# A graph layer on one core: one fp32 product per tile for the message sums and the sums of squares

## The diff under test

The one-hots and the messages of a tile now lie side by side in one buffer `mo` (32 one-hot columns, 96 of message, one of ones), three deep. Per tile one fp32 product takes the messages and the ones (97 columns) as the stationary side and one-hots and messages (128 columns) as the moving side; the four tiles add up in PSUM. Columns 0 to 31 of the result are the window's sums; columns 32 to 127 are the messages' products with each other, whose diagonal is the sum of squares. VectorE adds both parts from PSUM, the second to `msum` (96 x 96), and once at the end multiplies `msum` with the identity. The copies of the diagonal blocks, the fold, the squares and their accumulation are gone. The PSUM banks are dealt out anew (edge products and message sums one bank each, early counts two pairs), the early one-hots get four buffers, the early tiles are spread differently over the eleven steps of their group, and the order of the operations within a step changes on TensorE, ScalarE and VectorE.

```diff
-        msg = sb("msg", [P, 2, SUP, C + 1])
+        mo = sb("mo", [P, MB, SUP, W + C + 1])        # MB = 3
...
-        oh = sb("oh", [P, 4, SUP, W])
...
+        msum = acc[0:C, 0:1, :].rearrange("p t c -> p (t c)")
...
         def ps_r(k):
-            return bank[k % 2][0:C, :]
+            return bank[0][0:C, :]
         def ps_m(k):
-            return bank[2 + k % 2][:, 0:SUP * C].rearrange("p (t c) -> p t c", t=SUP)
+            return bank[1 + k % 2][:, 0:SUP * C].rearrange("p (t c) -> p t c", t=SUP)
         def ps_s(k):
-            return bank[4 + k % 2][:, 0:SUP * (C + 1)]
-        def ps_f(k):
-            return bank[2 + k % 2][0:C + 1, SUP * C:SUP * C + W]
+            return bank[3][0:C + 1, 0:W + C]
+        def ps_e(n):
+            return psum[:, (4 + n % 2 * 2) * 512:(6 + n % 2 * 2) * 512].rearrange("p (b f) -> p b f", b=2)[:, :, 0:HB]
...
         def gather(g, i, k):
...
-                if t == 3 and n >= 8:
-                    g.wait_ge(f_mm.sem, f_mm.at(n - 7))
...
         def edge_product(pe, i, k):
...
-            pe.wait_ge(r_ok.sem, r_ok.at(MT * i + k - 2))
+            pe.wait_ge(r_ok.sem, r_ok.at(MT * i + k - 1))
...
         def message_relu(act, i, k):
...
-            act.wait_ge(s_mm.sem, s_mm.at(MT * i + k - 2))
-            act.wait_ge(m_sq.sem, m_sq.at(MT * i + k - 2))
-            act.activation(msg[:, k % 2, :, 0:C], pre[:, k % 2, :, :], ACT.Relu).then_inc(m_ok.sem, 1)
-        def square(act, i, k):
...
-            act.activation(sq[:, k % 2, :, :], msg[:, k % 2, :, 0:C], ACT.Square).then_inc(m_sq.sem, 1)
-        def accumulate(dve, i, k):
...
-            dve.tensor_tensor(acc[:, :, :], acc[:, :, :], sq[:, k % 2, :, :], ALU.add).then_inc(m_acc.sem, 1)
+            act.wait_ge(s_mm.sem, s_mm.at(MT * i + k - MB))
+            act.activation(mo[:, k % MB, :, W:W + C], pre[:, k % 2, :, :], ACT.Relu).then_inc(m_ok.sem, 1)
...
         def sum_edges(pe, i, k):
...
-            pe.wait_ge(d_ok.sem, d_ok.at(MT * i + k - 2))
-            pe.matmul(ps_s(k), oh[:, k % 4, :, :].rearrange("p t w -> p (t w)"),
-                      msg[:, k % 2, :, :].rearrange("p t c -> p (t c)"), start=True, stop=True).then_inc(s_mm.sem, 1)
-        def keep_blocks(act, i, k):
...
-        def fold_blocks(pe, i, k):
...
+            pe.wait_ge(s_add.sem, s_add.at(MT * i + k - 1))
...
+            for t in range(SUP):
+                ins = pe.matmul(ps_s(k), mo[:, k % MB, t, W:W + C + 1], mo[:, k % MB, t, 0:W + C],
+                                start=(t == 0), stop=(t == SUP - 1))
+            ins.then_inc(s_mm.sem, 1)
         def add_window(dve, i, k):
...
-            dve.wait_ge(f_mm.sem, f_mm.at(MT * i + k))
-            dve.wait_ge(m_mm.sem, m_mm.at(last_message(MT * i + k + 4)))
+            dve.wait_ge(s_mm.sem, s_mm.at(MT * i + k))
...
-            dve.tensor_tensor(cols, cols, ps_f(k), ALU.add).then_inc(s_add.sem, 1)
+            dve.tensor_tensor(cols, cols, ps_s(k)[:, 0:W], ALU.add)
+            dve.tensor_tensor(msum, msum, ps_s(k)[0:C, W:W + C], ALU.add).then_inc(s_add.sem, 1)
...
-            j = 2 * m + second
+            j = GT * m // EARLY + place
...
         def early_counts(pe, k, second):
...
-            if n:
-                pe.wait_ge(n_ok, n)
+            if n >= 2:
+                pe.wait_ge(n_ok, n - 1)
...
 # TensorE, one step
-                        edge_product(pe, i, k)
                         early_counts(pe, MT * i + k, 0)
-                        fold_blocks(pe, *msgs.earlier(i, k, 6))
                         message_product(pe, *msgs.earlier(i, k, 2))
                         early_counts(pe, MT * i + k, 1)
+                        edge_product(pe, i, k)
                         sum_edges(pe, *msgs.earlier(i, k, 4))
+                        for place in range(2, PER_STEP):
+                            early_counts(pe, MT * i + k, place)
...
 # ScalarE, one step
-                        early_keep(act, MT * i + k - 1, 1)
+                        for place in range(1, PER_STEP):
+                            early_keep(act, MT * i + k - 1, place)
+                            if place == 1:
+                                edge_relu(act, *msgs.earlier(i, k, 1))
                         early_store(act, MT * i + k - 1)
-                        edge_relu(act, *msgs.earlier(i, k, 1))
                         message_relu(act, *msgs.earlier(i, k, 3))
                         early_keep(act, MT * i + k, 0)
-                        square(act, *msgs.earlier(i, k, 3))
-                        keep_blocks(act, *msgs.earlier(i, k, 5))
...
 # VectorE, one step
+                        add_window(dve, *msgs.earlier(i, k, 5))
                         add_gathered(dve, *msgs.earlier(i, k, 2))
                         onehot_T(dve, i, k)
                         window_rows(dve, i, k)
                         early_keys(dve, MT * i + k + 1)
                         early_onehots(dve, MT * i + k + 1, 0)
-                        accumulate(dve, *msgs.earlier(i, k, 3))
                         early_peak(dve, MT * i + k - 2)
                         early_onehots(dve, MT * i + k + 1, 1)
-                        add_window(dve, *msgs.earlier(i, k, 6))
-                        onehot(dve, *msgs.earlier(i, k, 1))
+                        onehot(dve, *msgs.earlier(i, k, 2))
+                        for place in range(2, PER_STEP):
+                            early_onehots(dve, MT * i + k + 1, place)
...
+                    dve.tensor_tensor(msum, msum, ident[0:C, 0:C], ALU.mult).then_inc(q_acc, 1)
...
         def tiles_of(c):                                # a later stage
-            return range(TK0 + c * KP, min(TK0 + (c + 1) * KP, TK))
+            return range(TK0 + (TK - TK0) * c // NCH, TK0 + (TK - TK0) * (c + 1) // NCH)
```

More of the change, by code:

```diff
@@ L43 @@
 NEARLY = 72
+PER_STEP = -(-GT // EARLY)
+MB = 3
 STREAMS = 3
@@ L206, in gnn_kernel @@
         pre = sb("pre", [P, 2, SUP, C])
-        msg = sb("msg", [P, 2, SUP, C + 1])
+        mo = sb("mo", [P, MB, SUP, W + C + 1])
+        mo_flat = mo[:, :, :, :].rearrange("p b t f -> p (b t f)")
+        oh = mo_flat[:, 0:4 * SUP * W].rearrange("p (b t w) -> p b t w", b=4, t=SUP)
+        msg = mo_flat[:, 4 * SUP * W:4 * SUP * W + 2 * SUP * (C + 1)].rearrange("p (b t f) -> p b t f", b=2, t=SUP)
         sq = sb("sq", [P, 2, SUP, C])
         acc = sb("acc", [P, SUP, C])
-        oh = sb("oh", [P, 4, SUP, W])
         wide_rows = sb("wide_rows", [P, 2, SUP, H])
@@ L374, in _ @@
                 g.memset(eps[:, :], EPS).then_inc(c_pool, 1)
-                g.memset(msg[:, :, :, C:C + 1], 1.0).then_inc(c_pool, 1)
+                g.memset(low_max[:, :], 0.0).then_inc(c_pool, 1)
                 g.memset(acc[:, 2:SUP, :], 0.0).then_inc(c_pool, 1)
@@ L378, in _ @@
                 g.memset(limits[:, :], 0.0).then_inc(c_pool, 1)
-                g.memset(low_max[:, :], 0.0)
                 g.memset(rep_g, 1.0).then_inc(c_pool, 1)
@@ L920, in gnn_kernel @@
         m_ok = signal("m_ok", 2)
-        m_sq = signal("m_sq", 2)
-        m_acc = signal("m_acc", 2)
         s_mm = signal("s_mm", 4)
-        d_ok = signal("d_ok", 2)
-        f_mm = signal("f_mm", 2)
         s_add = signal("s_add", 2)
[L927 to L930, removed]
+        one_ok = sem("one_ok")
+        q_acc = sem("q_acc")
+        X1 = 2 * ES + 2 * C
+        msum = acc[0:C, 0:1, :].rearrange("p t c -> p (t c)")
         HI = N // P + 1
@@ L934, in gnn_kernel @@
         NE = d.NE
-        X1 = X0 + W + 2 * (C + 1)
         X2 = X1 + (NE * GT + 1) // 2
         X3 = X2 + 2 * HI * P // 4
-        X4 = X3 + KW
-        X5 = X4 + P
+        X5 = X3 + KW
         rel_e = x_flat[:, X1:X2].bitcast(BF16)[:, 0:NE * GT].rearrange("p (n j) -> p n j", j=GT)
@@ L942, in gnn_kernel, with key_e @@
         stage_rows = x_flat[:, X2:X3].bitcast(BF16).rearrange("p (b f) -> p b f", b=2)
-        iota_e = x_flat[:, X3:X4]
-        key_e = x_flat[:, X3:X4].bitcast(BF16).rearrange("p (b f) -> p b f", b=2)
-        low_e = x_flat[:, X4:X5].bitcast(BF16).rearrange("p (b f) -> p b f", b=2)
+        iota_e = x_flat[:, X3:X5]
+        key_homes = [x_flat[:, X3:X5], sq[:, :, :, :].rearrange("p b t c -> p (b t c)")[:, 0:KW]]
+        low_e = wide_rows[:, :, :, :].rearrange("p b t c -> p (b t c)").bitcast(BF16).rearrange("p (b f) -> p b f", b=4)
+        def key_e(n):
+            return key_homes[n % 4 // 2].bitcast(BF16)[:, n % 2 * KW:(n % 2 + 1) * KW]
         iota_ke = x_flat[:, X5:X5 + HB].bitcast(F16)
@@ L978, in ps_r @@
         def ps_r(k):
-            return bank[k % 2][0:C, :]
+            return bank[0][0:C, :]
         def ps_m(k):
-            return bank[2 + k % 2][:, 0:SUP * C].rearrange("p (t c) -> p t c", t=SUP)
+            return bank[1 + k % 2][:, 0:SUP * C].rearrange("p (t c) -> p t c", t=SUP)
         def ps_s(k):
-            return bank[4 + k % 2][:, 0:SUP * (C + 1)]
-        def ps_f(k):
-            return bank[2 + k % 2][0:C + 1, SUP * C:SUP * C + W]
-        def last_message(k):
```

(101 more changed lines are left out.)

## What the kernel has to compute

```python
node_feat = _mlp(h, W_node, ...)
edge_feat = _mlp(edge_attr, W_edge, ...)          # 4 numbers per edge -> 96
row, col = edge_index
message = jnp.concatenate([h[row], h[col], edge_feat], axis=1)
message = _mlp(message, W_msg, ...)               # relu(m @ W + b), then normalised over all edges
agg = segment_sum(message, col, num_segments=n)
x = x + agg + node_feat
```

## Baseline

| what | value |
|---|---|
| median of 3 runs | 5586.94 us (5581.58 to 5589.83) |
| the profiled execution's own time | 5578.88 us |
| its span | 5577.2 us |
| busy over the span: PE, DVE, ACT, POOL | 79%, 70%, 76%, 71% |
| stretch 735 to 4160 us (messages, most of it): PE, DVE, ACT, POOL busy | 2559.85, 2429.49, 2890.83, 2588.60 of 3425 us |
| granted TensorE clock in that stretch | 0.86 |

### Its profile

How to read it: one execution, slowest core, us unless ns; L and a number is a source line. 1 busy time by engine, 2 the same in 40 slices (tenths; PEclk the granted TensorE clock), 3 DMA queues, 4 the chain that set the end, 5 groups by cost and what they waited for, 6 DMA issues and landing times. The chain is left out here.

```text
span 5577.2 us, 120252 instructions
## 1 busy us (share of the span) xinstructions
PE 4397.2 (79%) x31200; PEld 2921.9 (52%) x31200; DVE 3919.5 (70%) x12541; ACT 4248.7 (76%) x10444; POOL 3939.3 (71%) x4070
## 2 busy tenths in 40 slices
PE   6787847777777777777777777777777989999988
PEld 5321114544445544545554454454555767777877
DVE  3699957777777777777777777777775656666665
ACT  3587848888888888888888888888886346666664
POOL 3777766777777777777777777777776456766763
PEclk7555558888888888888888888889887579999998
DMA  4644423333333333333333333333333133333433
GB/s 144 217 138 132 138 84 105 110 108 110 98 109 107 110 108 108 109 108 110 108 108 109 108 109 108 110 108 108 109 109 99 40 110 129 129 129 124 134 129 124
DMA packets 362642, 640.67 MB, mean 115 GB/s; under 512 B 155252, under 2 KB 227460, under 8 KB 352500
## 3 DMA queue, kind: packets, MB, share of 16 engines
q1 hardware_dynamic: 206652, 317.61, 17.5%
q0 software_dynamic: 125872, 170.41, 12.9%
q10 hardware_dynamic: 29448, 144.96, 7.0%
HBM read 459.24 MB, written 173.28 MB: 113 GB/s over the span
## 5 line engine op out<-in xcount | busy, mean ns | idle before, releaser
L1010 POOL DMA_INDIRECT gbuf<-a_tab,src_i x2672 | 2619.2, 980 | 831.5 <-issue 707.8
L1237 ACT ACTIVATE x_all<-psum 128x588 fp8e4<-128x588 f32 x1512 | 1050.1, 694 | 394.2 <-PE psum L1223 376.0
L1223 PE MATMUL psum<-x_all 128*128 128x294 bf16 x3024 | 713.2, 322 | 792.5 <-DVE x_all L1212 530.4
L1110 DVE TENSOR_TENSOR pre<-psum,gbuf 128x384 f32<-128x384 f32 x806 | 449.4, 558 | 913.3 <-PE psum L1097 586.5
L1097 PE MATMUL psum<-rhs,lhs 128*128 128x96 f32 x6448 | 1045.2, 314 | 0.0
L1097 PEld LDWEIGHTS psum<-rhs,lhs 128*128 128x128 f32 x6448 | 927.0, 221 | 1.8
L2020 POOL DMA_INDIRECT sq<-t_tab,src_i x704 | 693.0, 984 | 304.7 <-PE psum L2076 169.6
L1223 PEld LDWEIGHTS psum<-x_all 128*128 128x128 bf16 x3024 | 227.1, 106 | 1093.1 <-DVE x_all L1212 977.1
L1151 ACT ACTIVATE x_all<-psum 32x97 f32<-32x97 f32 x3224 | 770.2, 239 | 29.7 <-PE psum L1141 1.0
L1141 PE MATMUL psum<-msg,oh 128*128 128x388 f32 x1612 | 785.3, 574 | 0.0
L643 POOL DMA_INDIRECT gbuf<-a_tab,src_i x536 | 510.5, 952 | 225.1 <-issue 162.2
(11 more groups left out here) (260 smaller groups left out, 7142.2 us busy)
## 6 DMA issues: line engine op xcount, KB each, us to landing
adj_tab<-x_all ACTq DMA_DIRECT2D x72, 1568.0 KB
gbuf<-a_tab,src_i POOLq DMA_INDIRECT x3224
x_all<-dst_row SPq DMA_DIRECT2D x806, 64.0 KB
nf<-adj_tab SPq DMA_DIRECT2D x36, 896.0 KB
x_all<-attr_parts SPq DMA_DIRECT2D x403, 72.0 KB
x_all<-adj_tab SPq DMA_DIRECT2D x36, 800.0 KB
x_all<-attr_parts ACTq DMA_DIRECT2D x795, 36.0 KB
gbuf<-adj_tab SPq DMA_DIRECT2D x36, 768.0 KB
```

The lines of the kernel that those rows point to most:

```text
L1010: g.indirect_dma_start(gbuf[:, k % 4, t, :], None, a_tab[:, :], bass.IndirectOffsetOnAxis(ap=src_i[:, first + t:first + t + 1], axis=0)).t ...
L1223: ins = pe.matmul(bank[6 + b][:, 0:HB], low_e[:, n % 2, :], key_e[:, n % 2, b * HB:(b + 1) * HB], start=True, stop=True)
L1237: act.activation(stage[:, e % 2, :, j * SLOT:(j + 1) * SLOT].rearrange("p (b h) s -> p b h s", b=2), counts.rearrange("p b (h s) -> p b h ...
```

## On the chip

About level: a run takes 0.17% less time than it did.

The changed kernel takes 5580.48 us (median of 20 runs, 5571.48 to 5595.95), the kernel before 5589.12 us (20 runs, 5581.58 to 5601.84): ratio 0.9983, 95% interval 0.9976 to 0.9991. That is 8.6 us less by the medians and 0.17% by the ratio: faster, and by little. The profiled execution has a span of 5570.2 us at a granted clock of 0.81.

A forecast was written before the change was run, and what follows sets the result against it. GpSimd's 2672 gathers, about 3430 us with issue, were taken to set the pace. Shorter gathers (10 to 20 us) and a shorter drain (a few) were summed as 5587 - 9 = 5578 us, between 5545 and 5620.

The forecast's parts named there:

- The gathers set the pace, and their number and issue stay.: GpSimd in the message loop: 2672 gathers at 980 + 305 = 1285 ns each cost about 3430 us, whatever other engines do.
- The work taken from the other engines lies off the path.: Per loop step, ScalarE loses 1.47 us and VectorE's accumulation 0.56 us; none of it lies on the path.
- TensorE's new products: TensorE per step: eight passes of 128 columns take about 1.7 us, replacing 1.22 us, half a microsecond more.
- the new add on VectorE: VectorE per step: a 96 x 96 add, estimated at 0.25 us, where the 0.56 us accumulation goes.
- A tenth to a fifth of the gathers' excess: Gather length on GpSimd: of 96 us excess over the median, 10 to 20 us go with VectorE's accumulation.
- The sum: 9 us off.: Whole kernel: 5587 - 9 = 5578 us, from shorter gathers and the shorter drain.
- The drain behind the last gather: End of the loop, after the last gather: a shorter drain gives a few us more.
- Strongest way to slower: TensorE's longer step holds back gathers: 0.1 us in each of 806 steps, about 5665 us; chance of slower 0.21.

The follow-up runs named there:

- the two-input compare of the keys: Changed kernel with both early one-hots made by tensor_tensor against the broadcast key instead of tensor_scalar: 5842.88 us, ratio 1.0469 to the kernel before.

## Looking back

### Why the prediction was right in the pace of the gathers and wrong in one term

The main cause of the small outcome: the message loop runs at the pace at which GpSimd issues its 2672 gathers, 976 ns of work and 305 ns of issue each, without a gap. The change took a third of ScalarE's work in the loop (2582.6 to 1756.8 us between 1000 and 4000 us) and a tenth of VectorE's (2154.6 to 1945.8), and none of that was being waited for. With two of the four gathers of a step left out, the kernel before took 5198.5 us and the changed one 4855.6: 343 us (one execution each, at granted TensorE clocks of 0.96 and 1.00 between 900 and 3500 us), against 8.6 with all gathers.

- *The gathers set the pace, and their number and issue stay.* Right: gathers and their issue filled 3200 of 3200 us before and after.
- *The work taken from the other engines lies off the path.* Right. TensorE's new products were estimated at 1.7 us per step by scaling with the columns and measured 1.31, hardly more than the 1.27 they replaced; the new add on VectorE was put at 0.25 us and took 0.243.
- *A tenth to a fifth of the gathers' excess, the time that they take beyond their usual 943 ns, goes with the accumulation of the squares, 10 to 20 us.* This is the step that failed. That VectorE's work lengthens gathers was right; the size was not. The gathers that the accumulation held had 24.9 of the 83.0 us of excess between 1000 and 4000 us, nearly a third, and taking the accumulation alone out of the kernel before made it 34 us faster (ratio 0.9944, 0.9931 to 0.9958). And a term was missing: in the new order of VectorE's step the messages' one-hot, an operation whose work the change left as it was, held 418 gathers instead of 180 in that stretch (42.8 us of excess instead of 25.4), and the targets' one-hot 158 instead of 97. Moving the messages' one-hot to the start of the step brought the changed kernel from 0.9983 to 0.9886 of the kernel before, some 54 us; reading one of its inputs from PSUM, to 0.9872.
- *The sum: 9 us off.* It is less than its own terms, 10 to 20 us and a few more. What the change took from the excess (37.2 us in those 3000 us) and what it added (28.6) nearly cancelled, so the measured 8.6 us met the sum by luck.
- *The drain behind the last gather gives a few us.* About one: from the last gather's start to the start of the last add of a window it is 10.1 us before, 9.0 after.
- *Strongest way to slower: the edge product, now late in TensorE's step, holds the gathers back.* It did not: between 900 and 4100 us GpSimd's idle entries that end with it are 71, of 0.3 us each, the length of any issue. With half of the gathers left out it did, 545.7 us in 567 waits: the dependence is real, and lay under GpSimd's pace.

Why a gather is held: it starts, meets a VectorE operation with two inputs in SBUF, and goes on when that ends; its last 0.82 us come after it. The Trainium skill, "SBUF — State Buffer", sections "SBUF: two separate sides" and "Who interferes with whom", says that VectorE's second read port is GpSimd's only one, so that a VectorE instruction with two SBUF inputs contends with a GpSimd instruction that reads SBUF and the later one blocks fully. The trace agrees: of the gathers that started in the messages' one-hot, 402 of 402 were held with both inputs in SBUF and 0 of 416 with one in PSUM; and of 89 that started in the accumulation 76 were held, while the other 13, which started within 0.01 us of it, took the usual 0.94 us and the accumulation 0.59 to 0.60 us instead of 0.55. The section "Who interferes with whom" tells that `tensor_tensor` was not seen to stall a DMA issued by GpSimd; for these gathers the measurement differs, with 1.27 us behind the accumulation where 0.94 is usual, and the measurement decides. Two inputs in SBUF are not the whole of it: the targets' and the early one-hots compare one tensor with a scalar per partition, and 28.8 of the 83.0 us of excess before end with them.

What stays open: why the new order put the messages' one-hot so often at a gather's start. A gather starts within 0.11 us of it in 418 of 702 steps between 1000 and 4000 us, before the change in 192 of 699; no run shows what brings the two into step.

### What to carry to other kernels

Where one engine issues without a gap, work taken from the others is worth nothing until that engine's own time per item falls: read whether its idle time is only issue, then ask what lengthens one item beyond its median. If the items are GpSimd's indirect DMAs, look at what VectorE runs when they start: an operation with two inputs in SBUF holds them until it ends. Here an input moved to PSUM (some 62 us), or another place in VectorE's order (some 54), gave six to seven times as much as the change itself (8.6). Before reordering an engine that is off the path, price what its order does to the engine that is on it.

### What the runs showed of the hardware

An indirect gather of 128 rows took GpSimd 0.94 us and 0.30 us of issue. One that started while VectorE was in an operation with two SBUF inputs ended 0.82 us after that operation (0.28, 0.54 and 0.77 us operations alike). Few escaped with at least 0.15 us of the operation left: none of 402 in the messages' one-hot, 3 of 624 in the two-input compare of the keys, and 13 of 89 in the accumulation, which began within 0.01 us of its start. An add of 0.56 us with one input in PSUM held none of 261. Compares with a scalar per partition held gathers too, but not from their first moment: of those that started in the early key compare (0.37 us) of the kernel before with at least 0.15 us of it left, 251 of 251 were held that came 0.08 us or more after its start, and 0 of 121 that came in the first 0.05 us.

Overlap with the accumulation later in the gather cost next to nothing: an accumulation that began 0.55 to 0.85 us after the gather's start left it at 950 ns on average (355 gathers). The targets' one-hot at a gather's end cost a little: 41 gathers of the kernel before ended 0.13 us after it, 3.0 us in all.
